# Layer 2's graph-convolution bias as a three-row bf16 matmul instead of a one-row fp32 matmul

**Trace summary.** One profiled execution on the slowest core, in us unless ns is written; L12 is line 12 of the kernel. 1 busy time (PEld: TensorE's weight loads), 2 busy tenths in 40 slices (PEclk: granted clock), 3 DMA queues, 4 the chain that ended last, 5 costly groups with the idle time before them and its releaser, 6 DMA issues.

```text
span 3213.2 us, 42526 instructions
## 1 busy us (share of the span) xinstructions
PE 3048.8 (95%) x13504; PEld 1825.2 (57%) x13504; DVE 2725.7 (85%) x2408; ACT 2566.1 (80%) x3084; POOL 794.6 (25%) x600
## 2 busy tenths in 40 slices
PE   4999999999999999999999999999999999999865
PEld 4665555555565555555655555555556555565422
DVE  7988888888888888881049999999999999999987
ACT  5899999999999999994467777777777677677642
POOL 3400000000000000000014444544444444444454
PEclk7999999999999999999999999999999999999988
DMA  7566666666666666664667767777777677777522
GB/s 223 161 203 195 197 198 191 196 192 202 202 202 192 200 198 194 193 198 147 184 220 277 273 243 257 276 272 256 257 253 278 244 270 270 252 252 266 207 88 86
DMA packets 329555, 696.21 MB, mean 217 GB/s; under 512 B 13865, under 2 KB 48178, under 8 KB 313010
## 3 DMA queue, kind: packets, MB, share of 16 engines
q1 hardware_dynamic: 329394, 694.28, 66.4%
HBM read 684.79 MB, written 9.44 MB: 216 GB/s over the span
## 4 chain that ended last, share of the span: by engine, by line
PE 34%; issue 29%; ACT 16%; POOL 12%; DVE 6%; SPq 1%; DMA 1%; ACTq 0%; POOLq 0%; DVEq 0%
PE ps_layer L470 14%; POOL y L785 10%; PE ps_layer L1129 7%; ACT edge L275 7%; ACT edge L269 7%; PE ps_layer L458 6%; PE ps_layer L1115 4%; DVE hs L1063 2%; ACT edge L261 1%; DVE adj_slot L337 1%; POOL whole L796 1%; PE ps_layer L1172 1%; DMA adj_slot<-in_adj_dram 1%; PE ps_layer L1164 1%; ACT whole L964 1%
## 5 line engine op out<-in xcount | busy, mean ns | idle before, releaser
L470 PE MATMUL ps_layer<-edge,msg 128*128 128x512 f32 x2048 | 939.8, 603 | 34.7 <-DVE yt L349 33.3
L1129 PE MATMUL ps_layer<-whole,h 128*128 128x512 f32 x2048 | 971.4, 597 | 0.0
L964 ACT ACTIVATE whole<-ps_layer 128x512 f32<-128x512 f32 x1024 | 555.2, 594 | 457.1 <-PE ps_layer L1115 455.9
L343 DVE SCALAR_TENSOR_TENSOR edge<-edge 128x2048 f32<-128x2048 f32 x256 | 598.2, 2337 | 155.9 <-ACT edge L275 155.7
L785 POOL TENSOR_TENSOR y<-y,hc 128x1024 f32<-128x1024 f32 x224 | 528.1, 2357 | 746.0 <-DVE hc L1072 745.7
L1063 DVE TENSOR_TENSOR_SCAN hs<-da,state,ps_layer 128x512 f32<-128x512 f32 x512 | 626.3, 1265 | 60.0 <-ACT da L948 50.4
L1115 PEld LDWEIGHTS ps_layer<-ident,adj_slot 128*128 128x128 f32 x4096 | 478.0, 141 | 269.3 <-issue 254.3
L470 PEld LDWEIGHTS ps_layer<-edge,msg 128*128 128x128 f32 x2048 | 376.2, 193 | 420.3 <-issue 418.8
L337 DVE SCALAR_TENSOR_TENSOR adj_slot<-adj_slot 128x2048 f32<-128x2048 f32 x256 | 590.4, 2306 | 17.5 <-DMA adj_slot<-in_adj_dram 16.3
L458 PEld LDWEIGHTS ps_layer<-ident,adj_slot 128*128 128x128 f32 x4096 | 467.4, 143 | 176.0 <-issue 85.3
L1115 PE MATMUL ps_layer<-ident,adj_slot 128*128 128x128 f32 x4096 | 538.8, 275 | 8.1 <-issue 7.7
(11 more groups left out here) (94 smaller groups left out, 1448.8 us busy)
## 6 DMA issues: line engine op xcount, KB each, us to landing
adj_slot<-in_adj_dram SPq DMA_DIRECT2D x512, 1024.0 KB, 5.8
bc_sb<-bc_rows SPq DMA_DIRECT2D x128, 1024.0 KB, 6.6
x_both<-in_x_dram SPq DMA_DIRECT2D x16, 256.0 KB, 6.3
out_dram<-x_both SPq DMA_DIRECT2D x16, 256.0 KB, 6.2
og<-out_dram SPq DMA_DIRECT2D x16, 256.0 KB, 7.3
out_dram<-og SPq DMA_DIRECT2D x16, 256.0 KB, 12.0
bc_rows<-xp SPq DMA_DIRECT2D x16, 64.0 KB, 2.6
b_bc<-in_L_gnn_B_dram SPq DMA_DIRECT2D x1, 512.0 KB, 16.1
```

The source lines that it names most:

```text
L343: nc.vector.scalar_tensor_tensor(out=e, in0=e, scalar=2.0, in1=e, op0=ALU.subtract, op1=ALU.mult).then_inc(expo_done, 1)
L470: ins = nc.tensor.matmul(acc, msg[:, j, :], edge[:, k % EDGES, b * GR:(b + 1) * GR], start=(j == 0), stop=(j == N // P - 1))
L964: nc.scalar.activation(whole[:, k % 2, b, :], bank(b % 2), ACT.Identity).then_inc(kept, 1)
L1129: ins = nc.tensor.matmul(acc, h2[:, j, :], whole[:, k % 2, b, :], start=first, stop=last)
```

**Starting point.**

| | before |
|---|---|
| profiled execution, its own time | 3214.94 us |
| span of its trace | 3213.2 us |
| TensorE matmul (PE) busy over the span | 3048.8 us (95%) |
| VectorE (DVE) busy | 2725.7 us (85%) |
| ScalarE (ACT) busy | 2566.1 us (80%) |
| GpSimd (POOL) busy | 794.6 us (25%) |
| 2065 to 2164 us, one group of layer 2 (99 us): PE busy | 96.22 us |
| the same: DVE, ACT busy | 92.70, 71.27 us |
| 1966 to 2065 and 2164 to 2263 us: PE busy | 98.93 us each |
| bias matmul L1141: records, first and last start | 128, 1571.5 to 3056.1 us |

**Task.**

```python
h = jnp.maximum(_layernorm(x), 0.0)
x = x + weights(adj) @ (h @ W + B)            # layer 1; weights: exp of -2(1/r - 1)^2 where r < 1
h2 = jnp.maximum(_layernorm(x), 0.0)
h = jax.nn.relu(adj @ h2 @ gcn_w + gcn_b)     # layer 2: graph convolution
h = _layernorm(h) * ln_g + ln_b
x = x + mamba(h)                              # projections, gates, a scan over 8192 rows, 16 states
```

**Modification.** The fp32 bias is split once into three bf16 rows (VectorE copies to bf16, subtracts, and repeats), three small DMAs put them on three partitions, and the ones become three bf16 rows. At k = 2 each of the four bias matmuls then contracts three bf16 rows instead of one fp32 row. The split comes before VectorE's work in layer 2, the DMAs at piece 8 of group 0, and TensorE waits for them once, in group 1.

```diff
+    gcn_b_parts = sb("gcn_b_parts", [1, PARTS, D], BF16)
+    gcn_b_rows = sb("gcn_b_rows", [PARTS, D], BF16)
+    ones_rows = sb("ones_rows", [PARTS, P], BF16)
...
-        nc.gpsimd.memset(ones_row[:, :], 1.0).then_inc(consts, 1)
+        nc.gpsimd.memset(ones_rows[:, :], 1.0).then_inc(consts, 1)
...
+                if isinstance(g, int) and (g, k) == (0, K // 2):
+                    sp.wait_ge(b_part, PARTS)
+                    for n in range(PARTS):
+                        sp.dma_start(gcn_b_rows[n:n + 1, :], gcn_b_parts[:, n, :]).then_inc(b_rows, 16)
...
+        for n in range(PARTS):
+            after(dve, b_less, n)
+            nc.vector.tensor_copy(gcn_b_parts[:, n, :], gcn_b_row[:, :]).then_inc(b_part, 1)
+            if n + 1 < PARTS:
+                dve.wait_ge(b_part, n + 1)
+                nc.vector.tensor_tensor(gcn_b_row[:, :], gcn_b_row[:, :], gcn_b_parts[:, n, :], ALU.subtract
+                                        ).then_inc(b_less, 1)
...
             if k == 2:
                 pe.wait_ge(at_ready, g)
                 after(pe, dt_arg, H * (g - 1))
+                if isinstance(g, int) and g == 1:
+                    pe.wait_ge(b_rows, 16 * PARTS)
                 for r in range(RB):
                     part = misc[:, r * D:(r + 1) * D]
-                    nc.tensor.matmul(part, ones_row[:, :], gcn_b_row[:, :], start=True, stop=False)
+                    nc.tensor.matmul(part, ones_rows[:, :], gcn_b_rows[:, :], start=True, stop=False)
                     ins = nc.tensor.matmul(part, at[:, r * P:(r + 1) * P], gcn_w_sb[:, :],
                                            start=False, stop=True)
```

More of the change, by code:

```diff
@@ L53 @@
 QUAD = 4
+PARTS = 3
 BANK = 512
@@ L511, in parameters @@
     gcn_b_row = sb("gcn_b_row", [1, D])
-    ones_row = sb("ones_row", [1, P])
+    gcn_b_parts = sb("gcn_b_parts", [1, PARTS, D], BF16)
+    gcn_b_rows = sb("gcn_b_rows", [PARTS, D], BF16)
+    ones_rows = sb("ones_rows", [PARTS, P], BF16)
     ln_g_sb = sb("ln_g_sb", [D, 1])
@@ L555, in make @@
         nc.gpsimd.memset(one[:, :], 1.0).then_inc(consts, 1)
-        nc.gpsimd.memset(ones_row[:, :], 1.0).then_inc(consts, 1)
-    return {"gcn_w_sb": gcn_w_sb, "gcn_b_row": gcn_b_row, "ones_row": ones_row, "ln_g_sb": ln_g_sb,
+        nc.gpsimd.memset(ones_rows[:, :], 1.0).then_inc(consts, 1)
+    return {"gcn_w_sb": gcn_w_sb, "gcn_b_row": gcn_b_row, "ones_rows": ones_rows,
+            "gcn_b_parts": gcn_b_parts, "gcn_b_rows": gcn_b_rows, "ln_g_sb": ln_g_sb,
             "ln_b_sb": ln_b_sb, "w_in_sb": w_in_sb, "conv_w_sb": conv_w_sb, "conv_b_sb": conv_b_sb,
@@ L576, in layer2 @@
     gcn_b_row = p["gcn_b_row"]
-    ones_row = p["ones_row"]
+    ones_rows = p["ones_rows"]
+    gcn_b_parts = p["gcn_b_parts"]
+    gcn_b_rows = p["gcn_b_rows"]
     ln_g_sb = p["ln_g_sb"]
@@ L652, in layer2 @@
     at_ready = sem("at_ready")
+    b_part = sem("b_part")
+    b_less = sem("b_less")
+    b_rows = sem("b_rows")
     gcn_ps = sem("gcn_ps")
```

**After the run.** Change in run time: +0.14%.

The changed kernel takes 3215.84 us (median of 22 runs, 3210.62 to 3224.24) against 3212.01 us before (22 runs): a ratio of 1.0014, interval 1.0008 to 1.0020. That is within 0.2%, on the slower side, and outside the range of 3191 to 3211 us. The profiled execution took 3213.90 us, its span is 3212.1 us.

A forecast was written before the change was run, and what follows sets the result against it. It took TensorE and VectorE, both nearly full in layer 2, to hand the lead to each other; 1.2 us saved per group, 19 us over 16 groups, halved to about 10 us, gave 3202 us, range 3191 to 3211 us.

The forecast's parts named there:

- should cost nothing that lasts: The one-time bias split and its small DMAs, done while group 0 has no scan: no lasting cost.
- The bias matmul's time: Four bias blocks per layer 2 group: 0.41 us each before, 0.11 us in bf16, 1.2 us saved per group.
- The handover between VectorE and TensorE: At k = 9 to 10, in about half the groups, TensorE awaits VectorE's u; arriving 1.2 us earlier only lengthens that wait.
- The predicted 3202 us: Whole kernel time, with about 10 us saved; chance 0.60 for faster by over 0.2%.
- TensorE's saving of 19 us: 1.2 us per group over 16 groups of layer 2, if TensorE set the pace all the time.
- most of 1.2 us in every other group: In the half of groups where TensorE arrives after u and VectorE waited for da, most of the saving comes through.
- The way to the other side: VectorE collides more with GpSimd's additions, or TensorE's bf16/fp32 switching costs: some 0.6 us per group, 3222 us; slower by over 0.2%: 0.07.

**Why the prediction was wrong.**

**The main cause: five VectorE instructions ahead of a loop.** The prediction said that splitting the bias happens once, while VectorE has nothing to do, and "should cost nothing that lasts". That step failed. The five instructions themselves run in an idle stretch, but with them ahead of layer 2's loop VectorE stands still for 1.96 to 2.85 us in each of five passes, right behind the jump back: 12.1 us in the trace ahead of the first product with a row of B, put down to issue (nothing that the profile shows), and none there before. With the split on GpSimd the kernel took 3204.59 us (ratio to before 0.9977); with 16 useless memsets more on VectorE 3201.91 us (0.9969); with the split kept but the bias in fp32 as before 3219.02 us (1.0021). From 0.9969 to 1.0014 the stall costs 0.45%, some 14 us (from 0.9977 it is 0.37%, some 12 us), and the gain of 0.31%, some 10 us, is gone. Single groups show it too: from VectorE's forming of u, once per group, to the next, a group with a jump back took 97.8 us with the 16 memsets and no fall of the clock, and 100.2 us in the changed kernel with a stall of 2.42 us. That the instructions act by moving the loop's code is the reading that fits these runs; none shows the fetching itself.

The Trainium skill's page "Runtime: NRT & Kernel Launch", section "Instruction fetch mechanics", says that an engine refills its instructions in blocks, and that a taken branch whose target is not held must wait for a fetch. The trace agrees in that there is such a wait, 1.1 to 1.4 us on issue behind each jump back, in all seven kernels; that it is a fetch, no trace here shows. The page calls the crossing from block to block mostly hidden; if the second wait is such a crossing, it is not hidden this close behind a jump. No run here shows where the blocks end.

**The bias matmul's time.** The prediction put the bf16 block at 0.11 us, from the transposes, and the saving at 1.2 us per group. It measured 0.15 us and 1.0 us. This was nearly right, and not what decided.

**The handover between VectorE and TensorE.** The prediction said that in about half of the groups TensorE would only wait longer for u. Without the stall it does: with the 16 memsets added the waits for u were 20.4 us in 13 waits over 1350 us (7.6 in 7 before), and between 2000 and 2800 us every other group took 97.8 us, as before. With the stall they grew to 28.9 us in 13.

**Where the 10 us come from.** The predicted 3202 us is what the kernel takes without the stall (3201.91 us), but not for the prediction's reason alone, so the agreement is in part luck. It halved TensorE's saving of 19 us and expected most of 1.2 us in every other group. Four such groups took 100.0 to 100.3 us before; with the 16 memsets two of them, free of falls of the granted clock, took 97.8 and 97.9 us: 2.3 us less, not 1.2. In each of the four of before the clock fell to its 1.2 GHz level right behind the one-row fp32 matmuls, with TensorE busy throughout (in the one near 2163 us, means of 0.53 and 0.62 over two stretches of 2 us), and there the next eight transposes and four matmuls took 4.27 us instead of 2.60. With nine transposes per group added to put TensorE's time back, and no fall, the four groups took 98.3 to 98.9 us. So in these executions some 1.6 of the 2.3 us go with the falls, and some 0.7 us with the shorter stretch. The prediction did not look at the clock inside a group. In whole times the shares are not settled: with the nine transposes the kernel took 3204.75 us (0.9975), without them 3201.91 us (0.9969), with overlapping intervals, and the latter still had three falls, behind waits, where the former had none.

**The way to the other side** that it named, collisions with GpSimd or a cost of going between bf16 and fp32 on TensorE, was not what decided: without the stall the kernel with the bf16 bias is the faster one (0.9969).

**What to carry to other kernels.**

Work that is done once ahead of a hardware loop is not free if the number of instructions ahead of the loop changes how the loop runs, as it did here: look for waits on issue just behind the jump back, on the engine that sets the pace, and if one is new, move the one-time work to another engine or shift the code by some instructions before judging the change. Where a small matmul lies between large ones, look at the granted clock in the microseconds behind it as well as at its own time.

**What the runs showed of the hardware that was not expected.**

A one-row fp32 matmul between 128-row ones was slower than one over 128 rows. With one row it took 0.41 us for its two records, and the 128-row matmul that follows 0.42 us where another bias block came behind it; with 128 rows each took 0.22 us. The Trainium skill's page "TensorEngine Tiling (Array Packing)", section "Key Properties", says that changing the tiling mode drains TensorE. That would fit the measurement if one row and 128 rows count as two modes, which no run here shows. The three-row bf16 matmul shows the same: 0.15 us for itself, and again 0.42 us for the fp32 matmul behind it.

The granted clock also fell to the 1.2 GHz level behind waits. In the kernel after TensorE waited 2.22 us for u until 2502.38 us, and then:

```profile
2502.00:2504.00 2.00, 1.62 (x2) 0.39 (x3) 2.00 (x3) 0.00 (x0) 0.46 (x1) 0.60 1.04 376
2504.00:2506.00 2.00, 2.00 (x4) 0.28 (x3) 1.97 (x3) 0.00 (x0) 2.00 (x2) 0.54 1.02 367
2506.00:2508.00 2.00, 2.00 (x11) 1.42 (x12) 2.00 (x2) 1.39 (x3) 0.01 (x1) 1.00 1.09 405
```

Most waits for u of that length had no such fall behind them: of the twelve of 2.2 to 2.7 us between 1650 and 3000 us, ten had none.
